# A graph network of six layers: the product of state and degree in the gated layers on POOL instead of DVE

## What was changed

The multiplication goes from DVE's loop to POOL's. POOL issues it for tile n - 2 behind the gathers of tile n, and for the last two tiles behind the last gathers. DVE made it for tile 0 ahead of its loop, and then, in each step, for the tile after the one that it makes one-hots for. The operation, its operands and its semaphores are the same.

```diff
@@ POOL, per layer
-                for n in range(TILES):
-                    gather(n)
+                def by_degree(a):
+                    pool.wait_ge(ld[a.r], ld_count(l, a))
+                    nc.gpsimd.tensor_tensor(pair_t[a.r][:, :, D:2 * D], pair_t[a.r][:, :, 0:D],
+                                            per_node(deg_big, a), ALU.mult).then_inc(dh_set, 1)
+
+                for n in range(TILES + (2 if l in GRU else 0)):
+                    if n < TILES:
+                        gather(n)
+                    if l in GRU and n >= 2:
+                        by_degree(Tile((n - 2) // SLOTS, (n - 2) % SLOTS))
@@ DVE, per gated layer
-                    def by_degree(a):
-                        dve.wait_ge(ld[a.r], ld_count(l, a))
-                        V.tensor_tensor(pair_t[a.r][:, :, D:2 * D], pair_t[a.r][:, :, 0:D],
-                                        per_node(deg_big, a), ALU.mult).then_inc(dh_set, 1)
-
-                    by_degree(Tile(0, 0))
-
                     def body(i):
                         for k in range(SLOTS):
-                            a, u2, ahead = tile_at(i, k, 0), tile_at(i, k, GSTATE), tile_at(i, k, -1)
+                            a, u2 = tile_at(i, k, 0), tile_at(i, k, GSTATE)
...
-                            if ahead.there:
-                                by_degree(ahead)
                             if u2.there:
                                 new_state(l, u2)
```

## The computation

```python
msg_in = jnp.concatenate([hv[dst], hv[src], e], axis=1)
msgs = msg_in @ W_msg[t] + b_msg[t]
a = jax.ops.segment_sum(msgs, dst, num_segments=num_nodes)
# gru cell
gi = a @ W_ih.T + b_ih
gh = h @ W_hh.T + b_hh
r = sigmoid(i_r + h_r); z = sigmoid(i_z + h_z)
n = tanh(i_n + r * h_n)
hv = (1.0 - z) * n + z * h
```

## The kernel as it stood

| | before |
|---|---|
| median of 3 runs | 5306.68 us (5306.2 to 5309.73) |
| profiled execution: time, span | 5307.36 us, 5305.5 us |
| busy PE, DVE, POOL, ACT | 4682.6, 4033.5, 3312.2, 1497.7 us |
| first and last `by_degree` (L1953) start | 2571.7 and 4612.3 us |
| `by_degree` on DVE, 196 times: min, median, max | 683, 686, 735 ns |
| PE busy in 2600 to 3550 us (within layer 3) | 950.00 of 950.00 us |
| PE busy in 3640 to 4600 us (within layer 4) | 899.55 of 960.00 us |

### Its profile

How to read it: one execution, slowest core, us unless ns; L and a number is a source line. 1 busy time by engine, 2 the same in 40 slices (tenths; PEclk the granted TensorE clock), 3 DMA queues, 4 the chain that set the end, 5 groups by cost and what they waited for, 6 DMA issues and landing times.

```text
span 5305.5 us, 89328 instructions
## 1 busy us (share of the span) xinstructions
PE 4682.6 (88%) x24939; PEld 3697.3 (70%) x24939; DVE 4033.5 (76%) x8734; ACT 1497.7 (28%) x3042; POOL 3312.2 (62%) x3261
## 2 busy tenths in 40 slices
PE   3675999989999788888799999989999999989998
PEld 3454667666666566666688888878777777757776
DVE  6554555549999899999655555557888888889999
ACT  1222000002222122222344444434334433312222
POOL 2332777767777677777566666636555555367776
PEclk9877999999999999999899999999999999989999
DMA  3554444434544433333333333323343333333333
GB/s 83 144 141 131 110 108 107 107 98 141 148 147 144 118 93 95 98 95 95 75 84 79 82 80 79 83 75 85 99 101 97 96 98 100 80 96 109 109 105 100
DMA packets 574806, 545.74 MB, mean 103 GB/s; under 512 B 342473, under 2 KB 343117, under 8 KB 574629
## 3 DMA queue, kind: packets, MB, share of 16 engines
q1 hardware_dynamic: 473958, 440.58, 27.4%
q0 software_dynamic: 100768, 104.32, 11.5%
HBM read 356.82 MB, written 187.77 MB: 103 GB/s over the span
## 4 chain that ended last, share of the span: by engine, by line
DVE 22%; PE 21%; issue 10%; POOL 9%; DVEq 2%; ACT 1%; DMA 1%; ACTq 0%; POOLq 0%; SPq 0%
POOL rows L1649 9%; PE psG L2121 7%; PE psG L2123 7%; PE psB L2107 4%; DVE oh L1874 3%; DVE st_t L1881 2%; DVE oh L1871 2%; PE psA L2100 2%; DVE d L1967 1%; DVE m L1917 1%; DVE d L1921 1%; DVE d L1914 1%; DVE z L2023 1%; DVE v L1891 1%; DVE out_w L1946 1%
## 5 line engine op out<-in xcount | busy, mean ns | idle before, releaser
L2149 PE MATMUL psA<-oh,rows 128*64 128x192 f32 (+9 forms) x7840 | 1648.3, 361 | 55.1 <-DMA rows<-xs,src_c 43.5
L2149 PEld LDWEIGHTS psA<-oh,rows 128*64 128x64 f32 (+1 forms) x7840 | 1200.2, 164 | 507.2 <-issue 112.0
L1649 POOL DMA_INDIRECT rows<-x,src_c x980 | 986.2, 1006 | 427.7 <-issue 296.5
L2121 PE MATMUL psG<-ra,aT 128*128 128x256 f32 x3136 | 959.7, 387 | 0.0
L2123 PE MATMUL psG<-rb,bT 83*128 83x256 f32 x3136 | 936.8, 379 | 0.0
L1649 POOL DMA_INDIRECT rows<-v,src_g x588 | 601.6, 1023 | 476.6 <-PE psB L2107 271.3
L1649 POOL DMA_INDIRECT rows<-x,src_g x588 | 598.0, 1017 | 380.4 <-PE psB L2107 188.2
L2121 PEld LDWEIGHTS psG<-ra,aT 128*128 128x128 f32 x3136 | 580.3, 190 | 128.7 <-issue 45.1
L2123 PEld LDWEIGHTS psG<-rb,bT 83*128 83x128 f32 x3136 | 595.7, 190 | 87.9
L1649 POOL DMA_INDIRECT rows<-h1s,src_c x490 | 490.4, 1001 | 164.5 <-issue 164.2
L1649 POOL DMA_INDIRECT rows<-xs,src_c x490 | 481.1, 982 | 162.1 <-issue 142.9
(11 more groups left out here) (159 smaller groups left out, 5595.7 us busy)
## 6 DMA issues: line engine op xcount, KB each, us to landing
x<-out_w SPq DMA_DIRECT2D x196, 256.0 KB
hd<-x SPq DMA_DIRECT2D x196, 256.0 KB
x<-out_w SPq DMA_DIRECT2D x98, 260.0 KB
hd<-x SPq DMA_DIRECT2D x98, 260.0 KB
xs<-res_t SPq DMA_DIRECT2D x98, 256.0 KB, 6.5
hd<-xs SPq DMA_DIRECT2D x98, 256.0 KB
h1s<-out_w SPq DMA_DIRECT2D x98, 256.0 KB
hd<-h1s SPq DMA_DIRECT2D x98, 256.0 KB
```

The lines of the kernel that those rows point to most:

```text
L1649: nc.gpsimd.indirect_dma_start(rows[r][:, k, D:D + w], None, layer_in[l], bass.IndirectOffsetOnAxis(ap=of[:, e:e + 1], axis=0)).then_inc(r ...
L2121: nc.tensor.matmul(psG[g][:, j, :], aT[b.q][:, c], RA[r2][:, :], start=True, stop=False)
L2149: ins = nc.tensor.matmul(quarter(sums, e), row, one, start=False, stop=(e == KS - 1 and g == 1), skip_group_check=True)
```

## Timing with the edit

New time over old: 1.0098, so slower.

The changed kernel takes 5359.92 us (median of 4 runs, 5359.32 to 5362.28) against 5308.2 us for the kernel before (4 runs): ratio 1.0098, 95% interval 1.0081 to 1.0116, so it is slower by about 52 us.

What follows compares the result with a forecast made beforehand. The prediction took TensorE to bound the gated layers. From 5306.7 us it added 34 us of fill and took off 2 us of one-hot waits, giving 5339; it predicted 5340 us, range 5326 to 5360 us.

Steps and rivals of the forecast that it cites:

- VectorE gains next to nothing from losing the product: Gated layers: the 0.69 us product runs during ScalarE's tanh; removing it gains a few hundredths of a microsecond per tile.
- The fill at the start of each layer: Start of each gated layer: first gate matmuls begin at about 2607.5, not 2590.85; 17 us per layer, 34 for two.
- the one-hot waits "stay nearly as they are": TensorE's waits for VectorE's one-hots, 60.2 us in all, hardly change; 2 us allowed as gain.

## Review

### Why the prediction was right in direction and too low in size

Forecast was a slower kernel at 5340 us, 33 us above 5306.7; measured were 52 us more (ratio 1.0098), at the very edge of the range of 5326 to 5360 us.

**The main cause.** Two costs make the 52 us. POOL issues each product behind the gathers of the next two tiles, so TensorE gets the first products of each gated layer late: 14.4 us in layer 3, and about 13 us in layer 4, whose first gate matmul came 36.4 us behind its first gather instead of 23.2. And in 22 of layer 4's 98 tiles, about once in four, POOL's product runs beside VectorE's centring for the layer norm, which then takes 1.82 us instead of 0.69 and delays the one-hots that TensorE waits for; with POOL's product held back until the one-hots were made, layer 4 took 22.5 us less. With the first 16 products of each layer back on VectorE and POOL's product held behind the one-hots in layer 4, the kernel took 5309.59 us against 5310.91 us before (ratio 0.9995, interval 0.9986 to 1.0005).

**VectorE gains next to nothing from losing the product: right.** The step was that the product stood in the shadow of the tanh; 2 us were allowed for it. With the product left out on both engines the kernel took 5300.36 us against 5303.58 us (ratio 0.9993, interval 0.9984 to 1.0003), and in the changed kernel VectorE waits for the tanh in the product's place, 196 times, 94.5 us in all. Layer 4 took 1089.0 us in that kernel and 1093.7 before, one profile each, so whether it gains some 5 us is not shown.

**The fill at the start of each layer: right in mechanism, too large.** Forecast were 17 us per gated layer, measured were 14.4 and about 13. In layer 3 the term was mis-sized because POOL's multiplication was taken at 1.44 us, from one of the same shape earlier in the kernel, and took 1.05, and because a tile's six gathers were taken at 7.7 us and took 7.4. In layer 4 the kernel before already needed 23.2 us from the first gather to the first gate matmul, and not layer 3's 21.9. The forecast also spoke of the products of tiles 0 and 1 alone. With those two made early the kernel still took 5358.67 us, because TensorE then waited 11.17 us for the product of tile 2; only with the first 16 on VectorE did the fill go (layer 3 took 990.3 us, against 988.7 before the change and 1003.1 with it).

**The step that failed: that the one-hot waits "stay nearly as they are".** The forecast counted what VectorE loses and what POOL gets, and put nothing for what the two engines do to each other when they run side by side. In layer 4 POOL ends its gathers at nearly the same point of every tile. In three tiles of four the product then mostly meets VectorE operations that read one operand, psG, from PSUM (the memory that the matmuls write), and those keep their 0.42 us. In the fourth VectorE is late by the layer norm's inverse roots, which it computes once in four tiles, and the product meets the centring, whose two tensor inputs are both in SBUF (the memory of the other tiles): it takes 1.13 us longer, the one-hots come that much later, and TensorE's waits for them go from 60.2 to 73.3 us in all. The one-hot matmuls behind these waits run slower as well: in layer 4 they took 226.3 us instead of 211.6, and behind one wait of 3.21 us the granted clock was 0.52 of full speed for 3.5 us. The collision's cost is thus about half longer waits and half slower matmuls. With POOL's product held back until the one-hots were made, nothing else changed, the centring took at most 694 ns, layer 4 fell from 1129.2 to 1106.7 us and the kernel to 5328.8 us (ratio 1.0043 instead of 1.0098).

The trace of before held a warning: POOL's other multiplication took 1041 to 1770 ns there for one and the same shape. The two of its 98 that ran beside no VectorE operation took 1.04 us; 75 others, all beside VectorE operations, took 1.4 us or more. The forecast read the mean of all as a price and not as a sign of contention.

The Trainium skill, "GPSIMD Engine Reference", section "Specifications", says that GpSimd's SBUF interfaces are shared with VectorE and contend with VectorE instructions that have two SBUF inputs or run in a two-port mode. The trace agrees for two SBUF inputs: 1.82 us beside POOL's product, 0.69 us without it.

### What to carry to other kernels

Before work goes from VectorE to POOL, look at what VectorE does at the time when POOL will do it, not only at whether POOL has room: an operation with both inputs in SBUF may be longer by the whole of POOL's, and if a critical one-hot or mask stands behind it, that lands on TensorE. A producer put into the queue of an engine that runs ahead is late by that lead at the start of every stage, and mending its first items only moves the wait to the next one. An operation that stands in the shadow of another engine's result can be worth next to nothing to remove (0.69 us of work per tile here, 0.03 us between the rows around it); the row behind it tells, by what it waits for once the operation is gone.

### What the runs showed of the hardware

- A POOL multiplication of 128x512 and a VectorE operation with two SBUF inputs took about as long together as one after the other: all 22 centrings that met the product took 1.81 to 1.90 us, about the sum of their own 0.69 and the product's 1.05. VectorE operations with one operand in PSUM kept their 0.42 us beside it (at most 423 ns).
- A VectorE one-hot (one tensor input, 128x168) reached 1653 ns with the change, against at most 551 ns before and a median of 301 ns. The four that took over 1 us each ran beside POOL's product; two others that met it kept 0.30 us, and what tells them apart stays open.
- POOL's multiplication of 128x512 took 1054 ns in the gated layers (1041 to 1158); the other one, at the kernel's start, took 1041 to 1770, and 1041 and 1042 in the two cases without a VectorE operation beside it.
